# A recommender head on one core: w_top in a buffer of its own, the pair packed in one run, six selections between the pair's products, and nearness products of 512 columns

## What was changed

w_top gets the space of hot, which is not in use yet. The pair is loaded in four pieces on one queue, with the small loads and the nearness table between them. The features are turned and copied early, and three of their rows are rearranged by small transfers, so that a nearness step is one product of 512 columns in place of four of 128. The three selections between the packs and the three among the products become six among the products, five products to each. Table 3's scores become the first to be chosen (SCORED), and choose(0) comes ahead of the move of the pair's scores. The keys' base is computed on chip, and the loop of extra rounds, which no item of this input enters, becomes one loop. The diff is cut to its core.

```diff
-SCORED = PAIR + BY_VEC
+SCORED = (BY_VEC[0],) + PAIR + (BY_VEC[1],)
...
-    near = np.zeros((P, J, P), np.float64)
+    near = np.zeros((P, P), np.float64)
     far = np.zeros((P, J, C), np.float64)
     c = np.arange(C)
+    for n in range(4):
+        near[32 * n], near[32 * n + 1], near[32 * n + 2] = 2 * q, -256, -1
     for j in range(J):
-        near[j, j] = 2 * q
-        near[J + j, j] = -256
-        near[2 * J + j, j] = -1
         far[64 + j, j] = 2 * c * BIG
         far[64 + J + j, j] = -256 * BIG
         far[64 + 2 * J + j, j] = -BIG
     far[64 + 3 * J, :] = -256 * BIG * (c * c // 256)
     far[64 + 3 * J + 1, :] = -BIG * (c * c % 256)
-    half = np.concatenate([near.reshape(P, -1), far.reshape(P, -1), np.eye(P)], 1)
+    half = np.concatenate([near, far.reshape(P, -1)], 1)
...
-        wt_sb = rows[1][:, :, :].rearrange("p c d -> p (c d)")[:, 0:TP * NTOP].rearrange("p (c n) -> p c n", c=TP)
         diags = sb("diags", [P, DIAGS, P])
         hot = sb("hot", [P, 2, J, P])
+
+        wt_sb = hot[:, :, :, :].rearrange("p n j q -> p (n j q)")[:, 0:TP * NTOP].rearrange("p (c n) -> p c n", c=TP)
...
-                for span in SPANS:
-                    made = eng.snap(extra // (2 * span) * (2 * span), min_val=0, max_val=MAX_ROUNDS)
-                    with eng.If(made + span <= extra):
-                        with eng.Fori(0, span) as one:
-                            one_round(eng.snap(made + one + 1, min_val=1, max_val=MAX_ROUNDS))
+                with eng.Fori(0, MAX_ROUNDS - 1 - STATIC) as one:
+                    with eng.If(one < extra):
+                        one_round(eng.snap(one + 1, min_val=1, max_val=MAX_ROUNDS))
...
             sp.dma_start(idx[:, :, :], sparse.rearrange("(p j) t -> p j t", p=P)).then_inc(idx_in, 16)
+
             blocks = w_top[0:T * D, :].rearrange("(c q) n -> q c n", q=P)
             sp.dma_start(wt_sb[:, 0:W_FIRST, :], blocks[:, 0:W_FIRST, :]).then_inc(w_first_in, 16)
-            sp.dma_start(wd_sb[:, :], w_top[T * D:T * D + D, :]).then_inc(small_in, 16)
-            sp.dma_start(dense_sb[:, :, :], dense.rearrange("(p j) f -> p j f", p=P)).then_inc(small_in, 16)
-            sp.dma_start(last_rows[:, :], tables[:, LAST, :]).then_inc(small_in, 16)
-
-            def pair_half(k):
+
+            def pair_rows(k, piece):
                 beside = (PAIR[1] - PAIR[0]) * VOCAB * D
-                sp.dma_start(rows[k][:, :, :].rearrange("p c d -> p (c d)"),
-                             bass.AP(tables.tensor, PAIR[0] * VOCAB * D + k * C * D,
-                                     [[C2 * D, P // 2], [beside, 2], [1, C * D]])).then_inc(pair_in[k], 16)
+                of = slice(piece * CP, (piece + 1) * CP)
+                sp.dma_start(rows[k][:, of, :].rearrange("p c d -> p (c d)"),
+                             bass.AP(tables.tensor, PAIR[0] * VOCAB * D + (k * C + piece * CP) * D,
+                                     [[C2 * D, P // 2], [beside, 2], [1, CP * D]])).then_inc(pair_in[2 * k + piece], 16)
 
             def whole(k, t):
                 sp.dma_start(rows[k][:, :, :].rearrange("p c d -> p (c d)"),
                              bass.AP(tables.tensor, t * VOCAB * D, [[C * D, P], [1, C * D]])).then_inc(vec_in[k], 16)
 
             sp.wait_ge(w_rest_in, 16)
-            pair_half(0)
-
-            sp.wait_ge(wsum_ready, 1 + TP - W_VEC)
-            pair_half(1)
-            sp.dma_start(half_sb[:, :].bitcast(U16), half_dram[:, :]).then_inc(half_in, 16)
+            pair_rows(0, 0)
+            sp.dma_start(wd_sb[:, :], w_top[T * D:T * D + D, :]).then_inc(small_in, 16)
+            sp.dma_start(last_rows[:, :], tables[:, LAST, :]).then_inc(small_in, 16)
+            pair_rows(0, 1)
+            sp.dma_start(dense_sb[:, :, :], dense.rearrange("(p j) f -> p j f", p=P)).then_inc(small_in, 16)
+            pair_rows(1, 0)
+            sp.dma_start(near.bitcast(U16), half_dram[:, 0:P]).then_inc(near_in, 16)
+            pair_rows(1, 1)
+            sp.wait_ge(features_t_ready, 1)
+            for n in range(4):
+                sp.dma_start(blocks_of[32 * n:32 * n + 3, :, :], features_t[0:3 * J, n, :]).then_inc(blocks_in, 16)
+            sp.dma_start(half_sb[:, P:].bitcast(U16), half_dram[:, P:]).then_inc(half_in, 16)
             sp.wait_ge(packed_ready, PIECES)
             whole(0, BY_VEC[0])
             sp.wait_ge(packed_ready, 2 * PIECES)
...
             act.wait_ge(w_first_in, 16)
             for c in range(W_VEC, W_FIRST):
                 sum_block(c)
+            act.wait_ge(features_turned, 1)
+            act.activation(features_t[:, :, :], ps_feat, ACT.Copy).then_inc(features_t_ready, 1)
...
             pack(0, 1)
             act.wait_ge(w_scale_ready, 1)
-            copy_turned(0)
-            for d in range(4):
+            for d in range(8):
                 make_diag(d)
-            copy_turned(1)
-            keep_weights(0)
             pack(1, 0)
-            copy_turned(2)
-            keep_weights(1)
             pack(1, 1)
-            keep_weights(2)
-            for d in range(4, 16):
-                make_diag(d)
-            act.wait_ge(features_turned, 1)
-            act.activation(features_t[:, :, :], ps_feat, ACT.Copy).then_inc(features_t_ready, 1)
-            for d in range(16, 24):
+            for d in range(8, 16):
                 make_diag(d)
             act.wait_ge(full_in, 16)
             for n in range(2):
                 for k in range(4):
                     mark_hot(n, k)
                     if k % 2:
-                        for d in range(24 + 8 * n + 4 * (k // 2), 28 + 8 * n + 4 * (k // 2)):
+                        for d in range(16 + 8 * n + 4 * (k // 2), 20 + 8 * n + 4 * (k // 2)):
                             make_diag(d)
-            for d in range(40, 44):
-                make_diag(d)
-            copy_turned(3)
-            for d in range(44, 50):
-                make_diag(d)
-            keep_weights(3)
-            copy_turned(4)
-            for d in range(50, 56):
-                make_diag(d)
-            keep_weights(4)
-            copy_turned(5)
-            for d in range(56, 62):
-                make_diag(d)
-            keep_weights(5)
-            for d in range(62, D):
+            for r in range(STATIC + 1):
+                copy_turned(r)
+                for d in range(32 + 5 * r, 37 + 5 * r):
+                    make_diag(d)
+                keep_weights(r)
+            for d in range(37 + 5 * STATIC, D):
                 make_diag(d)
...
             pe.wait_ge(ident_ready, 1)
             spread_row(0)
+            pe.wait_ge(features_ready, 1)
+            for t in range(4):
+                mm = pe.transpose(ps_feat[:, t, :], features[:, t, :, :, :], ident_h[:, :])
+            mm.then_inc(features_turned, 1)
...
-            pe.wait_ge(w_diag_ready, QUADS)
-            pe.wait_ge(masks_ready, 1)
-            turn_mask(0)
-            turn_mask(1)
-            select(0)
-            turn_mask(2)
-            select(1)
-            select(2)
             pe.wait_ge(prods_ready, 1)
             pe.matmul(ps_coef, ones[0:D, :], prods[:, :], start=True, stop=True).then_inc(coef_ready, 1)
...
-                for j in range(4 * k, 4 * k + 4):
-                    mm = pe.matmul(ps_near[k % 2][:, j - 4 * k, :], near[:, j, :], features_t[:, n, :], start=True, stop=True)
-                mm.then_inc(near_ready, 1)
+                pe.matmul(ps_near[k % 2][:, :, :], near[32 * n:32 * n + 3, :],
+                          blocks_of[32 * n:32 * n + 3, 4 * k:4 * k + 4, :], start=True, stop=True).then_inc(near_ready, 1)
...
             pe.wait_ge(partner_read, 1)
             pe.wait_ge(packed_ready, 2 * PIECES)
             dots_of_pair(0, 8)
-            pe.wait_ge(half_in, 16)
-            pe.wait_ge(features_ready, 1)
-            for t in range(4):
-                mm = pe.transpose(ps_feat[:, t, :], features[:, t, :, :, :], ident_h)
-            mm.then_inc(features_turned, 1)
-            dots_of_pair(8, 16)
-            pe.wait_ge(features_t_ready, 1)
+            pe.wait_ge(near_in, 16)
+            pe.wait_ge(blocks_in, 16 * 4)
             nearness(0, 0)
             nearness(0, 1)
-            dots_of_pair(16, 20)
+            dots_of_pair(8, 12)
             nearness(0, 2)
             nearness(0, 3)
-            dots_of_pair(20, 24)
+            dots_of_pair(12, 16)
             nearness(1, 0)
             nearness(1, 1)
-            dots_of_pair(24, 28)
+            dots_of_pair(16, 20)
             nearness(1, 2)
             nearness(1, 3)
-            dots_of_pair(28, 36)
-            pe.wait_ge(masks_ready, 2)
-            turn_mask(3)
-            dots_of_pair(36, 42)
-            select(3)
-            turn_mask(4)
-            dots_of_pair(42, 48)
-            select(4)
-            turn_mask(5)
-            dots_of_pair(48, 54)
-            select(5)
-            dots_of_pair(54, D)
+            dots_of_pair(20, 24)
+            pe.wait_ge(w_diag_ready, QUADS)
```

(113 more changed lines are left out.)

## The program it belongs to

```python
emb = jax.vmap(lambda tab, idx: tab[idx], in_axes=(0, 1))(tables, sparse_features)
sparse_vec = jnp.transpose(emb, (1, 0, 2)).reshape(B, NUM_TABLES * EMBED_DIM)
dense_vec = dense_features @ W_bot + b_bot
z = jnp.concatenate([sparse_vec, dense_vec], axis=1)
top = z @ W_top + b_top
out = jax.nn.sigmoid(jnp.mean(top, axis=1))
```

## Where the time went without the edit

| what | us |
| --- | --- |
| median of 3 runs (lowest, highest) | 105.48 (105.04, 105.83) |
| the profiled execution's own time | 105.97 |
| its span in the profile | 103.8 |
| busy: PE, DVE, ACT, POOL | 72.4, 79.0, 53.8, 58.3 |
| ACT's 64 diagonals (L484), busy | 19.9 |
| rows<-in_tables, four transfers of 3136 KB, median from issue to landing | 12.5 |
| the four packs on ACT (L491) begin | 18.95, 22.94, 29.37, 33.04 |
| the pair's products (L660) begin | 36.2 |
| the first choose (L706) begins | 69.12 |
| the last reads of the chosen scores (L1068) end | 101.1 |

### One profiled run, no edit

How to read it: one execution, slowest core, us unless ns; L and a number is a source line. 1 busy time by engine, 2 the same in 40 slices (tenths; PEclk the granted TensorE clock), 3 DMA queues, 4 the chain that set the end, 5 groups by cost and what they waited for, 6 DMA issues and landing times.

```text
span 103.8 us, 1401 instructions
## 1 busy us (share of the span) xinstructions
PE 72.4 (70%) x455; PEld 65.2 (63%) x455; DVE 79.0 (76%) x184; ACT 53.8 (52%) x130; POOL 58.3 (56%) x69
## 2 busy tenths in 40 slices
PE   0000697031883299999999999789799988996342
PEld 0000492020652299999799999679599987995331
DVE  3699999999999969999999991005899469594490
ACT  0563510699789994999999986210630017000000
POOL 3377777877777877777777777777874000000000
PEclk9999999999999556999999999999999999999955
DMA  2999999999999999961111111111111000000000
GB/s 62 340 328 409 379 439 372 443 395 388 359 442 429 399 347 388 456 257 33 25 25 28 32 28 33 25 25 25 25 25 25 6 0 0 0 0 9 3 3 3
DMA packets 5249, 18.21 MB, mean 175 GB/s; under 512 B 1543, under 2 KB 3655, under 8 KB 4727
## 3 DMA queue, kind: packets, MB, share of 16 engines
q1 hardware_dynamic: 2183, 15.12, 37.2%
q0 software_dynamic: 1888, 1.94, 8.1%
q10 hardware_dynamic: 1168, 1.03, 3.0%
HBM read 18.08 MB, written 0.01 MB: 174 GB/s over the span
## 4 chain that ended last, share of the span: by engine, by line
PE 48%; ACT 18%; DMA 17%; issue 8%; DVE 5%; DVEq 1%; ACTq 0%
PE ps_s L660 20%; DMA rows<-in_tables 12%; ACT packed L491 7%; ACT hot L478 6%; PE ps_sel L634 5%; DMA rows<-in_w_top 5%; PE ps_s L725 5%; PE ps_sel L708 5%; PE ps_a L708 3%; PE ps_turn L708 3%; ACT diags L484 2%; PE ps_near L654 2%; DVE picked L1068 1%; PE ps_turn L625 1%; PE ps_sel L706 1%
## 5 line engine op out<-in xcount | busy, mean ns | idle before, releaser
L439 POOL DMA_INDIRECT got<-in_tables,flat x43 | 41.6, 967 | 13.1 <-issue 13.1
L660 PE MATMUL ps_s<-packed,diags 128*128 128x196 f32 x128 | 26.3, 358 | 1.8 <-issue 1.8
L660 PEld LDWEIGHTS ps_s<-packed,diags 128*128 128x128 f32 x128 | 23.9, 204 | 2.0 <-issue 1.9
L484 ACT ACTIVATE diags<-ident,w_scale 128x128 f32<-128x128 f32 x64 | 19.9, 405 | 0.0
L434 POOL DMA_INDIRECT got_e<-in_tables,flat_e x16 | 15.8, 987 | 7.3 <-issue 4.6
L478 ACT ACTIVATE hot<-ps_near,full_sb 128x512 f32<-128x512 f32 x16 | 9.9, 684 | 13.7 <-PE ps_near L654 13.7
L491 ACT ACTIVATE packed<-rows 128x3136 f32<-128x3136 f32 x4 | 12.2, 3054 | 5.6 <-DMA rows<-in_tables 5.5
L1036 DVE TENSOR_TENSOR rows<-rows,ps_w 128x3136 f32<-128x3136 f32 x4 | 13.6, 3414 | 0.9 <-DMA rows<-in_tables 0.9
L596 PE MATMUL ps_a<-spread_in,ones 128*128 128x128 f32 x6 | 2.4, 497 | 14.2 <-DVE spread_in L848 11.1
L1068 DVE TENSOR_REDUCE picked<-ps_sel 128x4 f32<-128x392 f32 x8 | 4.4, 564 | 9.8 <-PE ps_sel L708 9.8
L596 PEld LDWEIGHTS ps_a<-spread_in,ones 128*128 128x128 f32 x6 | 1.5, 312 | 15.3 <-issue 11.1
(11 more groups left out here) (187 smaller groups left out, 122.0 us busy)
## 6 DMA issues: line engine op xcount, KB each, us to landing
rows<-in_tables SPq DMA_DIRECT2D x4, 3136.0 KB, 12.5
half_sb<-half_const SPq DMA_DIRECT2D x1, 936.0 KB, 17.4
rows<-in_w_top SPq DMA_DIRECT2D x1, 896.0 KB, 9.1
rows<-in_w_top ACTq DMA_DIRECT2D x1, 768.0 KB, 5.4
got<-in_tables,flat POOLq DMA_INDIRECT x43, 2.4
got_e<-in_tables,flat_e POOLq DMA_INDIRECT x16, 9.0
full_sb<-full_const ACTq DMA_DIRECT2D x1, 235.0 KB, 6.9
idx<-in_sparse SPq DMA_DIRECT2D x1, 208.0 KB, 2.6
```

The lines of the kernel that those rows point to most:

```text
L439: pool.indirect_dma_start(got[:, b, s, :], None, table_rows, bass.IndirectOffsetOnAxis(ap=flat[:, b, s:s + 1], axis=0)).then_inc(landed, 16)
L484: act.activation(diags[:, d % DIAGS, :], ident[:, :], ACT.Copy, scale=w_scale[:, d:d + 1]).then_inc(diag_made, 1)
L660: pe.matmul(ps_pair, diags[:, d % DIAGS, :], packed[:, d // 2, :, d % 2], start=d == 0, stop=d == D - 1).then_inc(diag_used, 1)
```

## A guess before measuring

TensorE was taken to bound the kernel from 36.21 us, with rows<-in_tables and ACT's four packs bounding it ahead of that. The terms -8.0 + 2.7 + 0.7 - 1.2 = -5.8 gave 99.7 us, range 97.4 to 102.4.

## Timing with the edit

New time over old: 0.962, so faster.

| | before | after |
| --- | --- | --- |
| median of 4 runs, us (lowest, highest) | 105.50 (105.04, 105.83) | 102.65 (101.30, 104.87) |
| the profiled execution's own time | 105.97 | 101.65 |
| its span | 103.8 | 99.8 |

The ratio of after to before is 0.962, with a 95% interval of 0.955 to 0.969.

What follows compares the result with a forecast made beforehand.

Steps and rivals of the forecast that it cites:

- four steps: Terms of the sum: products' start -8.0 us, product stage +2.7 and +0.7, chooses -1.2, the last 12.8 us unchanged.
- the last 12.8 us: End of the kernel, after the stretch to 91.04 us: claimed to stay as it was.
- The start of the products: Pair's first product after the packs: w_scale at 16.5 us, three packs, eight diagonals give 28.2 us, some 8 us earlier.
- the slower way that the prediction named: Small loads land only with the whole pair at about 25 us; products start at 37.6, time about 108; slower 0.06.
- The pair was put at 25 us: Loading before the packs: 6.4 MB plus about 1 MB from 6.2 us at 400 GB/s, some 19 us.
- The mechanism given for the start: Ahead of the products: the second half waits for w_top's sums in its buffer; freeing it, with packs unsplit, starts products earlier.
- The product stage: The pair's 64 products with nearness and six selection rounds: 33.3 us instead of 30.6, ending at about 62.2 instead of 66.8.
- the waits: In the product stage, for ACT's diagonals, hot masks and copies: under 1 us, entered as +0.7.
- The chooses: After the products: choose(0) covers ACT's copies of the halves, saving about 1.2 us; the other 22 us only reordered.

## Review

### Why the prediction was right in direction and size, and off in three of its four steps

**The main cause was a step that the prediction set to zero.** It let the last 12.8 us stand, from the third of the four choose steps to the end, and gave no term to the loop of extra rounds, which nobody enters. But VectorE, which ends the kernel, has to get past it, and six copies of its body stood there. The idle time ahead of VectorE's next instruction fell from 2.91 us to 0.63 with one copy. That is 2.2 of the 4.0 us by which the span fell; everything before it together brought 1.8. The new loop alone, put into the kernel before, gave a ratio of 0.981 (0.972 to 0.990). The old loops put back into the changed kernel gave 0.999 (0.993 to 1.005), where the change itself has 0.962 (0.955 to 0.969). So the code that is jumped over is the largest single cause, from half the gain to nearly all of it: the two tests differ, as far as the profiles show, by a second gap of 0.96 us that the old loops cost the changed kernel and not the kernel before; why, is open. The rest of the change is worth 1.9% beside the new loop and next to nothing beside the old ones. That the gap is a wait for instructions is argued and not shown: between 88 and 100 us three packets came on an instruction queue with the old loops in the changed kernel and one with the new, and in both profiles with a long gap one packet falls into it, while none falls into the short gaps. No run separated the length of the code from the number of branches in it. The Trainium skill, in "Runtime: NRT & Kernel Launch", section "Instruction fetch mechanics", says that a taken branch whose target lies outside the two pages at hand forces a fetch before execution can go on. The gaps and the packets here are in line with it.

**The start of the products: forecast 8 us earlier, measured 4.9** (36.21 to 31.31 us; 30.70 and 30.75 in two further runs with the same order of packs). The prediction added up the time at which w_scale, the scale of the diagonals, is ready, three packs and eight diagonals, and let the pair's bytes land before they are needed. Two numbers were too small.
- w_scale was put at 16.5 us and came at 18.91. It waited for the dense features, queued behind the pair's second piece: issued at 8.68 us, landed at 18.63. The Trainium skill, in "DMA: Bandwidth & Descriptors", section "Queues, rings and completion order", says that on each DMA engine the descriptors of a queue are consumed in ring order. This load agrees: with it ahead of the second piece, w_scale came at 16.87 us. It is a mild form of the slower way that the prediction named, with the small loads behind two pieces and not all four. The time given for that way does not add up: products at 37.6 us instead of 28.2 put 9.4 us on 99.7, which makes 109.1 and not about 108.
- The pair was put at 25 us. With the dense load moved forward, ScalarE waited for the last piece until 27.24 us. The rate was right and the bytes too few: from 6.2 to 27.2 us the changed kernel moved 8.4 MB at 400 GB/s, where the sum had 7.4 MB. It left out the rest of w_top: ScalarE waited for SyncE's part of it until 9.10 us, after the pair's first piece had been issued.

**The mechanism given for the start was wrong too.** The prediction said that the change frees the buffer and so brings the second half in earlier. With the wait for w_top's sums put back, that half was issued 2.6 us later and the products started at 30.70 us, no later at all. In the kernel before, too, ScalarE waited for the tables ahead of its first pack only, until 18.95 us, and for none of the second half. What makes the start earlier is work taken off ScalarE's chain of packs and moved ahead in it. With the pair in two transfers instead of four the start is 1.6 to 2.2 us later (32.93). With three selections between the packs it is 1.4 to 2.0 us later (32.69). The first half also lands 1.3 us sooner with only w_top and the indices ahead of it (17.63 us with two transfers, 18.95 before). If they simply add, which no run shows, the three come to 4.3 to 5.5 us, against a start that is 4.9 to 5.5 us earlier.

**The product stage: forecast 34.0 us with its waits, measured 33.13.** The forecast is 33.3 us of work and 0.7 of waits. The three added rounds of selection (1.08 us each) were priced rightly; what was too much is the first eight products (4.33 us instead of 5.1) and the waits (none in the chain), and the other 56 products and the nearness steps took 0.6 more than forecast. The added rounds outweigh what their removal from the packing brings. With the three selections put back between the packs the fastest run took 99.44 us against 101.30. Set against the run with the wait for w_top's sums put back, whose first eight products had the same pace, the start is 2.0 us later, the product stage 3.3 shorter, and the move costs about 1.3 us. This part of the change works against it.

**The chooses: forecast 1.2 us shorter, measured 0.6 longer.** This is the stretch from the last product to the last read of the third choose. The reordering itself worked: choose(0) starts the moment the products end, at 64.44 us, and where the clock held, in the run with the wait for w_top's sums put back, the stretch took 23.2 us (65.30 to 88.50) instead of 24.2, which is 1.0 of the 1.2 forecast. In the profile of the change TensorE's granted clock fell in it, and choose(1) paid: its first two groups took 1.66 and 1.54 us instead of 0.87 each. The windows show it (columns: stretch, busy time and count of PE, PEld, DVE, ACT, POOL, then granted clock, DMA share, GB/s), the changed kernel first, then the run with that wait:

```profile
71.20:75.30 4.10, 4.10 (x20) 3.86 (x21) 4.07 (x2) 1.05 (x2) 2.90 (x4) 0.58 0.14 24
```

```profile
72.00:76.30 4.30, 4.30 (x36) 4.07 (x37) 4.26 (x2) 1.11 (x2) 3.19 (x4) 1.00 0.12 23
```

The forecast of 99.7 us was thus near the two fastest runs (101.30 and 101.65) partly by luck, as errors of opposite sign met: 3.1 us too much at the start and 1.8 too much in the chooses against 0.9 too little for the stage and 2.2 for the loop (3.1 + 1.8 - 0.9 - 2.2 = 1.8, the distance of the two sums, -5.8 and -4.0).

### What to carry to other kernels

Look at how much code the last engine has to get past: here a body that is never entered cost 2.9 us where it stood six times in the program and 0.6 where it stood once, and the profile shows it only as an "issue" gap between two small instructions. When a buffer seems to hold back a transfer, see first whether anyone waits for that transfer; if, as here, the engine that reads it is held by its own order, an earlier issue wins nothing. Work moved from one serial stage into the next costs its full price there (3.3 us here), so it pays only if the stage it leaves shrinks by more (2.0 us here).

### What the runs showed of the hardware

TensorE's granted clock fell from 2.4 to 1.2 GHz in the chooses of some executions and not of others, with the same work before it. In the changed kernel TensorE had just waited 0.56 and 0.20 us for the hot masks, in 6 us of which it was busy for 5.24, and ran at a mean of 0.58 from 71.2 to 75.3 us. In the run with the wait for w_top's sums put back it waited 0.56 and 0.19 us and was busy for the same 5.24 of 6 us, and the clock was 1.00 over the same work. This makes the stretch 1.6 us longer (24.8 against 23.2). What triggers it was not tested.

The first eight products, after some 4.4 us in which TensorE stood idle, took 4.33 us in the changed kernel and 5.57 with that wait, against the 2.8 that eight take later (0.353 each), although the granted clock of the records stands at 1.00 there. In the kernel before eight took 5.12 us, and the clock stood at 0.50 from 36.2 to 40.6 us. The pace of the products is the safer reading.
